# Attention with a routed feed-forward: TensorE's steps of the y chain next to the products of values

## The chip, the core and the metric

The kernel runs on one core of a Trainium2 chip. The time is device microseconds of one execution. Three runs of the kernel before took 559.52, 555.86 and 561.47 us; their median is 559.52 us. A further execution was profiled.

## The reference

The input x has 32 batches of 256 tokens of 128 numbers. The block normalises x to xn and adds two results of xn to x: causal attention with 16 heads of width 8, and a mixture of 8 experts, of which each token takes two within a capacity. The part that matters here is the attention of one batch:

```
qkv = x @ Wqkv.T + bqkv                      # x: xn of 256 tokens
q, k = rotated q, k ; v                      # 16 heads, 8 wide
att  = softmax(causal(q k^T / sqrt(8)))      # 256 x 256 a head
y    = att v
out  = x_in + y @ Wproj.T + bproj + experts(xn)
```

## The kernel before

The work has three phases. In the first all tokens are normalised and projected, and the parts of q and k go to memory in f16. In the last the eight experts run, one unit each, and their rows are added to the output by indirect transfers. Between them is the attention phase, which the change touches.

It runs over 16 pairs of batches, `attend(n, u, h)` on every engine, with `n` the pair and `u`, `h` its parity and half. A pair has four steps `k`; `b_ = k // 2` is the batch in the pair and `s = k % 2` the half of the heads. An *even step* here is one with `s == 0`, an *odd step* one with `s == 1`, and a batch is one of each. The order of the work on each engine is that of the program text, written out by hand; semaphores alone tie the engines together.

In one step TensorE does, in this order: the opening scores of the step (`scores` 0 and 1, banks 0 and 1, L567), a task of maxima for the pair ahead (`max_task`, L576, banks 3 to 5), `scores` 2 (bank 2), the products of values of the *step before* (`weighted_sum`, L587, bank 6), a second task of maxima, `scores` 3 with the third chunks (L593, L594, banks 0 and 1 again), and one or two more tasks of maxima (L602, and L618 in even steps). An f16 score uses array tiles of 64 columns, the products of values fp32 tiles of 32 columns, and the other fp32 work all 128 columns; an fp32 matmul leaves two records in the profile, a transpose one. ScalarE takes three exponentials out of the scores' banks: the first (L714) of banks 0 and 1, the second (L717) of bank 2, the third (L725) of banks 0 and 1 again. The opening scores of a step wait for the third exponential of the step before:

```
need(pe, p_exp, 3 * m)      # L566, ahead of scores 0 and 1
```

VectorE reduces each task of maxima (L941), and a task may start when the reduction two tasks before it is done, as both use the same banks (L495).

What becomes of one batch's products is the y chain. ScalarE copies bank 6 to `y_u` (L722); TensorE transposes it in four pieces into bank 7 (L609); VectorE takes reciprocals of the sums (L956) and normalises to `y_n` (L959); TensorE transposes `y_n` in two pieces (L599, bank 7); ScalarE copies that to `y_t` (L730); TensorE projects it (`w_o`, L572, bank 7 again); VectorE adds the projection to the residual `x_res` (L934). All in bank 7, in turn. In the kernel before, a batch's chain takes its TensorE places so: `y_u` in the even step in which its products end, between the two tasks of maxima that follow the third chunks (L603 to L611), `y_n` in the odd step after that, right behind its third chunks (L595 to L600), and the projection in the even step after that, right behind its opening scores (L569 to L574).

SyncE issues the transfers: the copies of the maxima to memory and back as a row of `qt` (L391, L398), the heads of the pair after next (L394), the load of the residual's input `x_res` (L402) and, when both batches of a pair have their residual, the store of the pair (L405). GpSimd adds the output bias to `x_res` once it has landed (L1032) and then issues some of the indirect transfers that scatter token rows to expert slots (L1084), pair by pair.

## Time and profile before

| | |
|---|---|
| median of three runs | 559.52 us (555.86 to 561.47) |
| the profiled execution | 558.3 us, of which the span from the first to the last instruction is 556.5 us |
| TensorE matmul, busy | 481.2 us, 86% of the span |
| VectorE, ScalarE, GpSimd, busy | 358.4, 315.7, 303.9 us |
| mean granted TensorE clock | 0.95 |

PE is TensorE's matmuls, PEld its weight loads, DVE VectorE, ACT ScalarE, POOL GpSimd, SPq the queue that SyncE issues to. Times are us from the start of the span. In a timeline, consecutive instructions of one line and operation are one row; the second number is the time from the start of the first to the end of the last, and since matmuls are pipelined a row's end overlaps the next row's start. What counts on TensorE is therefore from one row's start to the next row's start. In brackets stands the idle time just before and what ended it. A clock of 1.00 is 2.4 GHz, of 0.50 1.2 GHz; a value between is a mean over a stretch that has both.

### The profile page before, as it was taken

To read this page: it belongs to the slowest core of one execution; us is meant where nothing else is said; L and a number is where in the kernel's file an instruction comes from. 1 tells how busy PE (TensorE), PEld (TensorE's weight loads), DVE (VectorE), ACT (ScalarE), POOL (GpSimd) and SP (SyncE) were. 2 spreads that over 40 slices of the span, in tenths; PEclk is the share of its full clock that TensorE was granted. 3 is DMA by queue.
4 is the path that set the end of the run, shared out by engine and by line. 5 is a ranking of instruction groups with operands and counts; after the bars stand their busy time and mean duration, and the time that the engine had idled before them with its cause. 6 is when DMAs were issued, how large, how long until landed. Compare 5 with 4: busy or idle time off the path is not lost.

```text
span 556.5 us, 25285 instructions
## 1 busy us (share of the span) xinstructions
PE 481.2 (86%) x10598; PEld 363.8 (65%) x10598; DVE 358.4 (64%) x730; ACT 315.7 (57%) x528; POOL 303.9 (55%) x293
## 2 busy tenths in 40 slices
PE   4599999768997999999999999999899987978870
PEld 2354545457785778877778788777778864565660
DVE  7978787778994777777777777777667821212120
ACT  3377777415665676676676666666566685323210
POOL 7578888910000088675476675675457300176775
PEclk9899999956996999999999999999989999999995
DMA  4167878750321214314324323324314113366543
GB/s 132 44 185 203 221 203 222 203 143 4 82 73 31 71 36 107 87 49 105 82 46 111 81 58 97 81 56 105 75 44 111 46 45 112 87 120 135 93 53 28
DMA packets 81936, 53.80 MB, mean 97 GB/s; under 512 B 12301, under 2 KB 78431, under 8 KB 80240
## 3 DMA queue, kind: packets, MB, share of 16 engines
q1 hardware_dynamic: 73136, 48.02, 33.1%
q0 software_dynamic: 8704, 4.32, 6.0%
q8 instruction: 83, 1.36, 1.1%
q14 instruction: 13, 0.11, 0.1%
HBM read 28.80 MB, written 29.95 MB: 106 GB/s over the span
## 4 chain that ended last, share of the span: by engine, by line
PE 66%; ACT 10%; DVE 9%; issue 6%; DMA 5%; POOL 2%; SPq 1%; POOLq 1%; ACTq 0%; DVEq 0%
PE PS L550 14%; PE PS L499 10%; PE PS L528 8%; PE PS L524 7%; PE PS L502 6%; ACT shared L725 5%; PE PS L464 5%; PE PS L637 4%; DMA stages<-slot_rows 4%; PE PS L572 4%; DVE mx L941 4%; ACT xd L662 3%; PE PS L448 3%; PE PS L609 3%; DVE qt L811 2%
## 5 line engine op out<-in xcount | busy, mean ns | idle before, releaser
L941 DVE TENSOR_REDUCE mx<-PS 128x4 f32<-128x1024 f32 (+3 forms) x224 | 202.0, 917 | 79.1 <-PE PS L502 78.5
L1084 POOL DMA_INDIRECT slot_rows<-xd x128 | 124.9, 976 | 41.3 <-issue 41.3
L524 PE MATMUL PS<-qt,kt 128*64 128x64 f16 x2048 | 111.7, 196 | 16.2 <-ACT shared L725 11.4
L499 PE MATMUL PS<-kt,qt 65*64 65x64 f16 (+2 forms) x1536 | 103.4, 232 | 8.7 <-DVE mx L941 8.6
L502 PE MATMUL PS<-kt,qt 128*64 128x64 f16 x2048 | 109.5, 200 | 1.3 <-issue 1.0
L524 PEld LDWEIGHTS PS<-qt,kt 128*64 128x64 f16 x2048 | 90.3, 112 | 22.1 <-issue 15.9
L528 PE MATMUL PS<-qt,kt 65*64 65x192 f16 (+2 forms) x1536 | 103.4, 224 | 0.1
L725 ACT ACTIVATE shared<-PS 128x1024 f32<-128x1024 f32 x64 | 65.5, 1023 | 53.3 <-PE PS L528 53.3
L499 PEld LDWEIGHTS PS<-kt,qt 65*64 65x64 f16 x1536 | 76.7, 114 | 26.9 <-DVE mx L941 13.0
L1032 POOL TENSOR_TENSOR shared<-shared,b_all 128x512 f32<-128x512 f32 x16 | 20.4, 1274 | 134.4 <-DMA shared<-x 134.4
L502 PEld LDWEIGHTS PS<-kt,qt 128*64 128x64 f16 x2048 | 88.1, 114 | 4.7 <-issue 1.9
L714 ACT ACTIVATE shared<-PS 128x1024 f32<-128x1024 f32 x64 | 65.5, 1023 | 41.2 <-PE PS L524 40.4
L550 PE MATMUL PS<-shared,vp 128*32 128x256 f32 (+3 forms) x2048 | 85.7, 308 | 0.8 <-issue 0.8
L528 PEld LDWEIGHTS PS<-qt,kt 65*64 65x64 f16 x1536 | 81.0, 112 | 0.2 <-issue 0.2
L1100 POOL DMA_INDIRECT out<-x_in,meta_i x32 | 49.4, 1545 | 48.5 <-DVE x_in L990 30.6
L550 PEld LDWEIGHTS PS<-shared,vp 128*32 128x32 f32 x2048 | 58.5, 112 | 22.2 <-issue 2.5
L776 DVE SCALAR_TENSOR_TENSOR shared<-PS,b_qk_sb,cf_sb 128x512 f32<-128x512 f32 x64 | 45.1, 740 | 1.6 <-PE PS L464 0.5
L1025 POOL TENSOR_TENSOR parts<-shared,parts 128x512 f16<-128x512 f32 x32 | 36.5, 1162 | 12.5 <-ACT parts L673 12.5
L1022 POOL TENSOR_TENSOR shared<-shared 128x512 f32<-128x512 f32 x32 | 40.0, 1273 | 5.4 <-DVE shared L776 5.1
L717 ACT ACTIVATE shared<-PS 128x512 f32<-128x512 f32 x64 | 38.0, 594 | 8.0 <-PE PS L524 5.6
L990 DVE TENSOR_TENSOR x_in<-PS,meta 128x512 f32<-128x512 f32 x8 | 5.5, 690 | 48.0 <-PE PS L637 48.0
L753 ACT ACTIVATE shared<-PS 128x512 f32<-128x512 f32 x32 | 18.8, 598 | 31.1 <-PE PS L519 28.0
(104 smaller groups left out, 646.1 us busy)
## 6 DMA issues: line engine op xcount, KB each, us to landing
qk_parts<-parts SPq DMA_DIRECT2D x32, 256.0 KB, 2.6
kt<-qk_parts SPq DMA_DIRECT2D x32, 192.0 KB
qt<-qk_parts SPq DMA_DIRECT2D x32, 192.0 KB
x_in<-x SPq DMA_DIRECT2D x16, 256.0 KB, 3.2
qk_parts<-parts SPq DMA_DIRECT2D x32, 128.0 KB, 2.5
shared<-x SPq DMA_DIRECT2D x16, 256.0 KB, 4.1
out<-shared SPq DMA_DIRECT2D x16, 256.0 KB, 4.3
slot_rows<-slot_fill SPq DMA_DIRECT2D x16, 132.0 KB, 3.2
```

The costliest lines, as they stand in the source:

```text
L499: nc.tensor.matmul(view[KQ * s:KQ * s + KQ, j, 0:KQ * chunk], columns(qt[v][b_], OPEN_ROWS, s, pr, chunk, chunk + 1), columns(kt[v][b_], O ...
L502: ins = nc.tensor.matmul(view[KQ * s:KQ * s + KQ, j, KQ * chunk:KQ * chunk + KQ], columns(qt[v][b_], P, s, pr, chunk, chunk + 1), columns( ...
L524: ins = nc.tensor.matmul(dst[KQ * s:KQ * s + KQ, 0:KQ], columns(kt[u][b_], P, s, pr, c, c + 1), columns(qt[u][b_], P, s, pr, c, c + 1), st ...
L528: ins = nc.tensor.matmul(dst[KQ * s:KQ * s + KQ, KQ:T - KQ * c], columns(kt[u][b_], OPEN_ROWS, s, pr, c, c + 1), columns(qt[u][b_], OPEN_R ...
L550: ins = nc.tensor.matmul(dst, vp[b_][:, c, HP // 2 * s + j, :], pe_t[q][:, off:off + T - KQ * c], start=(s == 0 and c == 0), stop=(s == 1 ...
L714: nc.scalar.activation(pe_t[q][:, 0:2 * UNIT], bank(0, 2), ACT.Exp, scale=SCALE).then_inc(p_exp, 1)
L725: nc.scalar.activation(pe_t[q][:, 3 * UNIT:5 * UNIT], bank(0, 2), ACT.Exp, scale=SCALE).then_inc(p_exp, 1)
L776: nc.vector.scalar_tensor_tensor(out=rot[u][:, j, :].rearrange("p (b t) -> p b t", b=2), in0=bank(j).rearrange("p (b t) -> p b t", b=2), s ...
L941: nc.vector.reduce_max(mx[:, b_, pairs[0]:pairs[-1] + 1, chunk], view[:, :, 0:KQ * (chunk + 1)], AX).then_inc(mx_done, 1)
L1022: nc.gpsimd.tensor_tensor(rot[u][:, 2 * s, :], rot[u][:, 2 * s, :], rot[u][:, 2 * s + 1, :], ALU.add).then_inc(sum_done, 1)
L1084: nc.gpsimd.indirect_dma_start(slot_dram, bass.IndirectOffsetOnAxis(ap=xd_i[:, t, ROW + c:ROW + c + 1], axis=0), xd[:, t, 0:ROW], None, bo ...
L1100: nc.gpsimd.indirect_dma_start(a["out"], bass.IndirectOffsetOnAxis(ap=meta_i[u][:, t:t + 1], axis=0), eo[u][:, t, :], None, bounds_check=N ...
```

## The change

On TensorE all three groups of the chain now stand directly ahead of `weighted_sum`, behind `scores` 2. In an even step they are the projection of the batch three behind (`batch_at(n, k, 3)`) and then the transposes of `y_n` of the batch two behind; in an odd step the transposes of `y_u` of the batch one behind. The projection writes the second half of bank 7 (columns 256 to 511), the transposes of `y_n` the first. Counted from the end of a batch's products, `y_u`'s transposes, `y_n`'s transposes and the projection come one, one and two steps later than before.

ScalarE's copy of `y_t` moves from behind the third exponential of an odd step to behind the second exponential of an even step, ahead of the copy of `y_u`. VectorE's residual moves in the even step from between the first and the second reduction to between the second and the third, and waits also for the copy of `y_t` of the next batch, which reads the same bank; the reciprocals and the normalisation move from the end of the even step to the odd step, behind its first reduction. SyncE stores a pair at the first half of the pair after next, and loads `x_res` at the second half of a pair in place of the first. The last projection and the last residual stand behind the loops, and in the pair past the end the first expert's transposes and products come one step later.

```
+def batch_at(n, k, behind):
+    return 2 * n + k // 2 - behind
+def exists(batch):
+    return within(batch, 0, B)
 def pair_of(view, n):
...
                         sp.dma_start(qt[w][b_][D_ROWS:D_ROWS + 1], rows[None]).then_inc(m_in[b_], 16)
-                    if b_ == 0:
-                        if within(n, 0, PAIRS):
-                            need(sp, sum_stored[u], 16 * h)
-                            sp.dma_start(x_res[u], pair_of(x_v, n)).then_inc(xres_in[u], 16)
-                        if within(n, 1, PAIRS + 1):
-                            sp.wait_ge(res_done, 2 * n)
-                            sp.dma_start(pair_of(out_v, n - 1), x_res[w]).then_inc(sum_stored[w], 16)
+                    if b_ == 0 and within(n, 2, PAIRS + 2):
+                        sp.wait_ge(res_done, 2 * n - 2)
+                        sp.dma_start(pair_of(out_v, n - 2), x_res[u]).then_inc(sum_stored[u], 16)
+                    if b_ == 1 and within(n, 0, PAIRS):
+                        need(sp, sum_stored[u], 16 * h)
+                        sp.dma_start(x_res[u], pair_of(x_v, n)).then_inc(xres_in[u], 16)
...
             attend(PAIRS, 0, PAIRS // 2)
+            attend(PAIRS + 1, 1, PAIRS // 2)
             units(sp, load_unit, 2, UNITS)
...
                 pe.wait_ge(p_exp, 3 * STEPS * 2)
-                pe.wait_ge(res_done, 2)
-                pe.wait_ge(yt_done, 3)
+                pe.wait_ge(yn_done, 3)
+                pe.wait_ge(res_done, 1)
+                pe.wait_ge(yt_done, 2)
                 for i in range(2):
...
+            def project(batch):
+                pe.wait_ge(yt_done, batch + 1)
+                for j in range(2):
+                    ins = nc.tensor.matmul(bank(7)[:, T + P * j:T + P * j + P], y_t[:, P * j:P * j + P], w_o[:],
+                                           start=True, stop=True)
+                ins.then_inc(out_ps, 1)
             def weighted_sum(q, b_, s):
...
                         scores(u, b_, s, 1).then_inc(s_ps, 1)
-                    if s == 0 and behind:
-                        pe.wait_ge(yt_done, 2 * n - 1 + b_)
-                        for j in range(2):
-                            ins = nc.tensor.matmul(bank(7)[:, P * j:P * j + P], y_t[:, P * j:P * j + P], w_o[:],
-                                                   start=True, stop=True)
-                        ins.then_inc(out_ps, 1)
                     if ahead:
...
                         scores(u, b_, s, 2).then_inc(s_ps, 1)
+                    if s == 0:
+                        if exists(batch_at(n, k, 2)):
+                            pe.wait_ge(yn_done, batch_at(n, k, 2) + 1)
+                        if exists(batch_at(n, k, 3)):
+                            project(batch_at(n, k, 3))
+                        if exists(batch_at(n, k, 2)):
+                            for j in range(2):
+                                ins = nc.tensor.transpose(bank(7)[:, P * j:P * j + P], y_n[:, j, :], ident)
+                            ins.then_inc(yt_ps, 1)
+                    if s == 1 and exists(batch_at(n, k, 1)):
+                        batch = batch_at(n, k, 1)
+                        pe.wait_ge(yu_done, batch + 1)
+                        need(pe, yt_done, batch)
+                        need(pe, res_done, batch - 1)
+                        for s_ in range(2):
+                            for j in range(2):
+                                ins = nc.tensor.transpose(bank(7)[:, P * (2 * j + s_):P * (2 * j + s_) + P],
+                                                          y_u[:, s_, P * j:P * j + P], ident)
+                        ins.then_inc(ytr_ps, 1)
...
                         third_chunks(u, b_, s).then_inc(s_ps, 1)
-                    if (k == 1 and behind) or (k == 3 and main):
-                        done = 2 * n - 1 if k < 2 else 2 * n
-                        pe.wait_ge(yn_done, done + 1)
-                        for j in range(2):
-                            ins = nc.tensor.transpose(bank(7)[:, P * j:P * j + P], y_n[:, j, :], ident)
-                        ins.then_inc(yt_ps, 1)
                     if ahead:
                         max_task(n + 1, w, hw, b_, 4 * s + 2)
-                    if (k == 0 and behind) or (k == 2 and main):
-                        done = 2 * n - 1 if k < 2 else 2 * n
-                        pe.wait_ge(yu_done, done + 1)
-                        need(pe, res_done, done)
-                        for s_ in range(2):
-                            for j in range(2):
-                                ins = nc.tensor.transpose(bank(7)[:, P * (2 * j + s_):P * (2 * j + s_) + P],
-                                                          y_u[:, s_, P * j:P * j + P], ident)
-                        ins.then_inc(ytr_ps, 1)
-                    if isinstance(n, int) and (n, k) == (PAIRS, 0):
+                    if isinstance(n, int) and (n, k) == (PAIRS, 1):
                         slots_transposed(0, 0, 0)
-                    if isinstance(n, int) and (n, k) == (PAIRS, 1):
+                    if isinstance(n, int) and (n, k) == (PAIRS, 2):
                         pe.wait_ge(p_exp, 3 * STEPS * PAIRS)
...
                 attend(n, n % 2, n // 2)
+            pe.wait_ge(res_done, B - 1)
+            project(B - 1)
...
                         nc.scalar.activation(pe_t[q][:, 2 * UNIT:3 * UNIT], bank(2), ACT.Exp, scale=SCALE).then_inc(p_exp, 1)
+                    if k % 2 == 0 and exists(batch_at(n, k, 2)):
+                        act.wait_ge(yt_ps, batch_at(n, k, 2) + 1)
+                        need(act, out_ps, batch_at(n, k, 2))
+                        nc.scalar.copy(y_t[:], bank(7)[:, 0:T]).then_inc(yt_done, 1)
                     if (k == 0 and behind) or (k == 2 and main):
...
                         nc.scalar.activation(pe_t[q][:, 3 * UNIT:5 * UNIT], bank(0, 2), ACT.Exp, scale=SCALE).then_inc(p_exp, 1)
-                    if (k == 1 and behind) or (k == 3 and main):
-                        done = 2 * n - 1 if k < 2 else 2 * n
-                        act.wait_ge(yt_ps, done + 1)
-                        need(act, out_ps, done)
-                        nc.scalar.copy(y_t[:], bank(7)[:, 0:T]).then_inc(yt_done, 1)
                     if k == 1 and main:
...
+            def add_residual(batch, v, bias_added, b_):
+                dve.wait_ge(out_ps, batch + 1)
+                dve.wait_ge(yt_done, batch + 2 if within(batch, 0, B - 1) else B)
+                dve.wait_ge(xres_done, bias_added)
+                rows = x_res[v][:, 2 * b_:2 * b_ + 2, :]
+                nc.vector.tensor_tensor(rows, bank(7)[:, T:2 * T].rearrange("p (j d) -> p j d", j=2),
+                                        rows, ALU.add).then_inc(res_done, 1)
+            def normalise(batch):
+                dve.wait_ge(ytr_ps, batch + 1)
+                need(dve, yt_ps, batch)
+                v3 = bank(7).rearrange("p (c r) -> p c r", r=CH)
+                v4 = v3[:, :, 0:2 * (DH + 1)].rearrange("p c (s r) -> p c s r", s=2)
+                nc.vector.reciprocal(y_r[:], v4[:, :, :, DH]).then_inc(yr_done, 1)
+                yv = y_n[:].rearrange("p j (c s d) -> p (j c) s d", c=HP, s=2)
+                dve.wait_ge(yr_done, batch + 1)
+                nc.vector.tensor_tensor(yv, v4[:, :, :, 0:DH],
+                                        y_r[:, :, :, None].to_broadcast([P, 2 * HP, 2, DH]), ALU.mult).then_inc(yn_done, 1)
             def attend(n, u, h):
...
                     for t in range(4 * s, (4, TASKS)[s]):
-                        if t == 1 and behind:
-                            dve.wait_ge(out_ps, 2 * n - 1 + b_)
-                            dve.wait_ge(xres_done, n)
-                            rows = x_res[w][:, 2 * b_:2 * b_ + 2, :]
-                            nc.vector.tensor_tensor(rows, bank(7)[:, 0:T].rearrange("p (j d) -> p j d", j=2),
-                                                    rows, ALU.add).then_inc(res_done, 1)
+                        if t == 2 and exists(batch_at(n, k, 3)):
+                            add_residual(batch_at(n, k, 3), (u, w)[b_], n - 1 + b_, 1 - b_)
                         if ahead:
...
                             nc.vector.reduce_max(mx[:, b_, pairs[0]:pairs[-1] + 1, chunk], view[:, :, 0:KQ * (chunk + 1)], AX).then_inc(mx_done, 1)
+                        if t == 4 and exists(batch_at(n, k, 1)):
+                            normalise(batch_at(n, k, 1))
                     if ahead and s == 1:
...
                         nc.vector.transpose(mxt[:, b_, :], mx16[:, b_, :]).then_inc(mt_done, 1)
-                    if (k == 0 and behind) or (k == 2 and main):
-                        done = 2 * n - 1 if k < 2 else 2 * n
-                        dve.wait_ge(ytr_ps, done + 1)
-                        need(dve, yt_ps, done)
-                        v3 = bank(7).rearrange("p (c r) -> p c r", r=CH)
-                        v4 = v3[:, :, 0:2 * (DH + 1)].rearrange("p c (s r) -> p c s r", s=2)
-                        nc.vector.reciprocal(y_r[:], v4[:, :, :, DH]).then_inc(yr_done, 1)
-                        yv = y_n[:].rearrange("p j (c s d) -> p (j c) s d", c=HP, s=2)
-                        dve.wait_ge(yr_done, done + 1)
-                        nc.vector.tensor_tensor(yv, v4[:, :, :, 0:DH],
-                                                y_r[:, :, :, None].to_broadcast([P, 2 * HP, 2, DH]), ALU.mult).then_inc(yn_done, 1)
             sweep(dve, attend, -1, 3, 13, 17)
+            add_residual(B - 1, 1, PAIRS, 1)
```

## Rows read from the trace of the kernel before

**Rows 1.** The page, busy time by engine and the chain that ended last, by engine.

```profile
PE 481.2 (86%) x10598; PEld 363.8 (65%) x10598; DVE 358.4 (64%) x730; ACT 315.7 (57%) x528; POOL 303.9 (55%) x293
...
PE 66%; ACT 10%; DVE 9%; issue 6%; DMA 5%; POOL 2%; SPq 1%; POOLq 1%; ACTq 0%; DVEq 0%
```

**Rows 2.** Stretches: length, busy time and instructions of PE, PEld, DVE, ACT, POOL, then clock, DMA.

```profile
227.53:237.62 10.09, 9.73 (x298) 8.14 (x299) 7.67 (x13) 6.87 (x11) 5.63 (x7) 1.00 0.45 99
...
446.50:455.05 8.55, 7.25 (x186) 5.67 (x187) 2.23 (x6) 6.75 (x11) 1.26 (x1) 1.00 0.13 36
```

**Rows 3.** Timeline of PE, even step: start us, length us, line, operation, count, idle before.

```profile
227.53 0.22 PE L524 MATMUL PS<-qt,kt 128*64 128x64 f16 x2 [0.36 <-ACT shared L725]
...
228.13 0.71 PE L572 MATMUL PS<-w_o_sb,y_t 128*128 128x128 f32 x4
...
228.77 0.27 PE L499 MATMUL PS<-kt,qt 65*64 65x192 f16 x2
...
231.59 0.25 PE L499 MATMUL PS<-kt,qt 65*64 65x192 f16 x2
...
232.15 0.66 PE L609 MATMUL PS<-cf_sb,y_u 128*128 128x128 f32 x4
...
232.73 0.22 PE L499 MATMUL PS<-kt,qt 65*64 65x64 f16 x2
...
233.01 0.20 PE L524 MATMUL PS<-qt,kt 128*64 128x64 f16 x2
```

**Rows 4.** Timeline of PE, the odd step behind it.

```profile
233.54 0.25 PE L499 MATMUL PS<-kt,qt 65*64 65x128 f16 x2
...
236.34 0.44 PE L599 MATMUL PS<-cf_sb,y_n 128*128 128x128 f32 x2
...
236.71 0.25 PE L499 MATMUL PS<-kt,qt 65*64 65x128 f16 x2
...
237.62 0.22 PE L524 MATMUL PS<-qt,kt 128*64 128x64 f16 x2 [0.36 <-ACT shared L725]
```

**Rows 5.** Timeline of ACT in the same batch.

```profile
230.95 0.59 ACT L722 COPY y_u<-PS 128x512 f32<-128x512 f32 x1 [0.65 <-PE PS L550]
...
231.79 1.02 ACT L725 ACTIVATE shared<-PS 128x1024 f32<-128x1024 f32 x1 [0.25 <-PE PS L528]
...
236.46 1.02 ACT L725 ACTIVATE shared<-PS 128x1024 f32<-128x1024 f32 x1 [1.25 <-PE PS L528]
```

**Rows 6.** Timeline of DVE in the same batch.

```profile
229.47 1.23 DVE L941 TENSOR_REDUCE mx<-PS 128x4 f32<-128x1024 f32 x1 [0.73 <-PE PS L502]
...
230.61 0.41 DVE L934 TENSOR_TENSOR shared<-PS,shared 128x256 f32<-128x256 f32 x1
...
231.34 0.69 DVE L941 TENSOR_REDUCE mx<-PS 128x4 f32<-128x512 f32 x1 [0.32 <-PE PS L502]
...
232.26 1.82 DVE L941 TENSOR_REDUCE mx<-PS 128x4 f32<-128x1024 f32 x2 [0.23 <-PE PS L502]
```

**Rows 7.** Timeline of PE, the last pair and the tail behind it.

```profile
455.05 0.22 PE L524 MATMUL PS<-qt,kt 128*64 128x64 f16 x2 [0.84 <-ACT shared L725]
...
463.79 0.71 PE L572 MATMUL PS<-w_o_sb,y_t 128*128 128x128 f32 x4 [1.01 <-ACT y_t L730]
...
464.43 1.29 PE L550 MATMUL PS<-shared,vp 128*32 128x256 f32 x32
...
466.43 0.66 PE L609 MATMUL PS<-cf_sb,y_u 128*128 128x128 f32 x4 [0.71 <-ACT y_u L722]
...
466.92 0.60 PE L511 MATMUL PS<-cf_sb,stages 128*128 128x128 f32 x4
```

**Rows 8.** The page, DMA issues: out<-in, queue, count, size each, median us to landing.

```profile
shared<-x SPq DMA_DIRECT2D x16, 256.0 KB, 4.1
out<-shared SPq DMA_DIRECT2D x16, 256.0 KB, 4.3
```

**Rows 9.** A stretch late in the attention phase, columns as in group 2.

```profile
404.25:411.25 7.00, 7.00 (x160) 5.61 (x162) 4.06 (x7) 4.20 (x7) 4.76 (x5) 0.76 0.32 75
```

## The prediction

> **What bounds the kernel now.** I read four views, from coarse to fine. The page's busy shares and its chain of what ended last [rows 1] put TensorE in front: it is busy for 86% of the span and holds 66% of the chain, more than six times the share of ScalarE or VectorE. The table of stretches [rows 2] then shows what that hides: in one batch of the attention phase TensorE is busy for 9.73 of 10.09 us, but in a batch of the last pair, which has no maxima to compute, for only 7.25 of 8.55 us. In that batch TensorE has nothing to do while it waits. TensorE's timeline of one batch in order [rows 3, 4] shows for what. A batch is an even step (227.53 to 233.01, 5.48 us) and an odd step (233.01 to 237.62, 4.61 us). Each step's opening scores may start only when the third exponential of the step before has been read out. In the odd step that wait is open: 0.36 us of idle time before 237.62, put down to the exponential. In the even step it isn't, and ScalarE's rows [rows 5] say why. From the start of the third exponential to TensorE's next step there are 237.62 - 236.46 = 1.16 us (1.02 us of work and 0.14 us of hand-over). In the even step it starts at 231.79, so TensorE could go on at 232.95, and it does at 233.01: the maxima (231.59, 232.73) and y_u's transposes (232.15) just cover it. So both steps stand at the limit of this loop: **scores of the third chunk, third exponential, next step's scores.** The time of a step is the time from its start to its third exponential, plus 1.16 us, unless TensorE has more than that to do behind the third chunk. Work *ahead* of the third chunk lengthens the step; work *behind* it is free up to that length.
>
> **The change, part by part.** It takes three groups that stood apart (projection; transposes of y_n; transposes of y_u) and puts them directly ahead of the products of values. The products stand ahead of the third chunk. Two of the groups stood behind it, where they were cover.
>
> *Even step.* The projection leaves its place after the opening scores and comes back a few places later, with the two transposes of y_n behind it. Leaving saves its 228.77 - 228.13 = 0.64 us, and the break behind the scores: 0.60 us from 227.53 to 228.13, against 0.53 us for the same scores in the odd step (233.01 to 233.54), so 0.07 us [rows 3, 4]. Coming back costs 0.64 us again, plus the two transposes. Two take 0.37 us (236.34 to 236.71) and four 0.58 us (232.15 to 232.73), so one more costs 0.105 us and two in a group already open 0.21 us. Sum -0.07 - 0.64 + 0.64 + 0.21 = +0.14 us ahead of the third exponential, which stood 4.26 us into the step: 4.26 + 0.14 + 1.16 = 5.56 us, against 5.48 us. Taking y_u's 0.58 us out from behind the third chunk saves nothing: what remains there (0.56 us from 231.59 to 232.15, 0.28 us from 232.73 to 233.01) is under the wait. **Even step +0.08 us.**
>
> *Odd step.* y_u's four transposes come ahead of the products: +0.58 us. y_n's 0.37 us leaves a place where TensorE waited anyway and saves nothing. The third exponential stood at 236.46 - 233.01 = 3.45 us, so 3.45 + 0.58 + 1.16 = 5.19 us, **+0.58 us**.
>
> *What the joining saves or costs.* No row has a transpose directly ahead of the products, but the tail has a projection there: its four matmuls at 463.79, the products at 464.43, again 0.64 us, as ahead of f16 scores [rows 7]. And y_u's transposes followed by transposes of the same shape take 466.92 - 466.43 = 0.49 us instead of 0.58 us. So 0.09 us is lost where the shape changes from 128 to 32 columns, and nothing where it stays. The sums above hold that. If only a change of type cost something, which one join in the tail can't exclude, each step would be 0.09 us shorter. The Trainium skill has a rule that speaks against the change here (TensorEngine Tiling, Key Properties): changing the tiling mode drains the engine. By that rule each new join pays, as in the tail's row, and the batch costs what I have.
>
> *VectorE* [rows 6]. The residual (0.41 us) moves from a gap ahead of the second reduction (231.34) to between it and the third (232.26), and TensorE's first maxima of the odd step need the third's result. In 232.26 + 1.23 = 233.49 and TensorE's start at 233.54 they already meet; the row holds two reductions, 1.23 us is what the first takes as the twin of another 1,024 wide. With 0.41 us behind a reduction of 0.69 us that started at 231.34 the third can't start before 232.3 to 232.45 (back to back, or slightly overlapped as elsewhere), 0.05 to 0.2 us later. The step's start is measured from the same third chunk, so this comes out as TensorE's wait: I take **+0.10 us** (0 to 0.3) in the odd step. The normalisation moves to the odd step, where VectorE has idle time; its results are wanted half a batch later.
>
> *Other engines and queues, at nothing.* ScalarE's copy of y_t comes ahead of its copy of y_u, which waits 0.65 us for the products anyway; y_u's copy of twice the columns takes 0.59 us, so y_t's fits in that wait [rows 5]. Without it the third exponential, queued behind both, would come later by as much. The new waits of TensorE (y_n, y_u, y_t, residual) are for results of a step before. SyncE's store of the output now waits for a residual long done, and the load of the residual's input goes half a pair later on the queue, behind the copies of the maxima; with about 4 us each to land [rows 8] against a need a pair later it is hidden, and so are GpSimd's bias and the scatters queued behind that. If that cover were gone, VectorE's residual would be late, and after it bank 7.
>
> *The sum.* Batch: 0.08 + 0.58 + 0.10 = 0.76 us. 27 batches have all of it (the second of pair 1 to the last of pair 14): 20.5 us. Pair 15 has no maxima, so 2 x (0.14 + 0.58) = 1.4 us. The first three batches get y_u's 0.58 us twice and lose one projection of 0.64 us: +0.5 us. In the tail the projection no longer waits 1.01 us for a copy [rows 7], but the last one waits for a residual of 0.41 us: -0.3 us (-1.0 to +0.4). Total +22.1 us on the profiled execution's 558.3 us: 580.4. That execution lies 1.2 us under the median of the three runs, which would give 581.6. I say **580.5 us**.
>
> **Rivals.** (a) *Joins without a drain:* 0.18 us less a batch, 5 us less in all, 575 us; with no wait on VectorE either 572. For it: most of the joined groups are fp32 throughout. Against: 464.43 in [rows 7]. (b) *Not slower:* TensorE's own work and not the exponential sets the step. Then only its work counts: 5.48 + 0.14 - 0.58 = 5.04 us, and 4.61 - 0.36 (its idle time) - 0.37 + 0.58 = 4.46 us, so 0.59 us less a batch, 17 us less over 29 batches, 541 us. It decides if the third exponential comes back within what is left behind the third chunk, 0.56 + 0.28 = 0.84 us (even) and 237.62 - 0.36 - 236.71 = 0.55 us (odd); it takes 232.95 - 231.59 = 1.36 us. The last pair speaks against it: with no maxima behind the third chunk TensorE stood idle for 0.84 us before 455.05 [rows 7]. (c) *The clock:* TensorE now idles in every step. From 404.25 to 411.25 the granted clock was 0.76 on the mean, part of it at 1.2 GHz, and an even step took 7.00 us [rows 9], 1.5 us more. One step in five so hit would be 11 steps, 16 us more, 597 us. Against: the last pair idles as much (1.30 of 8.55 us) and has 1.00, that is 2.4 GHz, throughout [rows 2].
>
> **How the numbers follow.** My sum 0.78 (574 to 590: -2.7 to +5.4 us for VectorE's wait, 0.7 us either way for the tail, 3 us for how far runs differ), (a) 0.08, (c) 0.08, (b) 0.06. The range is 570 to 590: it takes in (a) and leaves (b) and (c) out. The runs shown lie within 1% of each other, so under that no change can be told: faster 0.05, same 0.04, slower 0.91.
>
> **What would show it.** Right: both steps of the changed kernel have idle time before their opening scores, put down to the third exponential, 1.16 us after its start; even steps near 5.5 us, odd near 5.3 us; TensorE's busy share of a batch falls from 96% to under 90%. Wrong on the joins: products starting 0.1 us after the last transpose. Wrong on VectorE: no wait ahead of the odd step's maxima, or one over 0.3 us. The forecast falls if the third exponential starts earlier in the odd step, or if TensorE goes on sooner than 1.1 us after it.

## The result and the profile after

The changed kernel takes 568.81 us (median of 5, 567.25 to 573.55) beside 558.86 us for the kernel before on the same chip: ratio 1.0224 [1.0175, 1.0274]. It is slower, as forecast, and clear of the noise; whether by more than 2% the interval leaves open. But it is slower by 10 us where the forecast had some 22 us. 580.5 us was too much; 568.8 lies just under the low end of its range.

The page of the changed kernel: busy time (us, share of the span, instructions), the chain that ended last, and TensorE's opening scores (busy, mean ns, idle ahead of it and who ended it).

```profile
PE 475.1 (83%) x10598; PEld 362.2 (63%) x10598; DVE 358.2 (63%) x730; ACT 315.9 (55%) x528; POOL 303.9 (53%) x293
...
PE 65%; ACT 15%; DVE 6%; issue 6%; DMA 4%; POOL 2%; SPq 1%; POOLq 1%; ACTq 0%; DVEq 0%
...
L536 PE MATMUL PS<-qt,kt 128*64 128x64 f16 x2048 | 111.2, 197 | 41.6 <-ACT shared L749 38.8
```

Beside [rows 1], ScalarE has gone from 10 to 15% of the chain and TensorE's busy share from 86 to 83%. The opening scores now wait 38.8 us in all for the third exponential (L749).

One batch in TensorE's timeline of the changed kernel (start us, length us, line, operation, count, idle before). It answers to [rows 3, 4].

```profile
208.03 0.22 PE L536 MATMUL PS<-qt,kt 128*64 128x64 f16 x2 [0.85 <-ACT shared L749]
...
208.51 0.28 PE L511 MATMUL PS<-kt,qt 65*64 65x192 f16 x2
...
209.33 0.71 PE L560 MATMUL PS<-w_o_sb,y_t 128*128 128x128 f32 x4
209.88 0.38 PE L600 MATMUL PS<-cf_sb,y_n 128*128 128x128 f32 x2
210.19 1.29 PE L570 MATMUL PS<-shared,vp 128*32 128x256 f32 x32
...
212.18 0.25 PE L511 MATMUL PS<-kt,qt 65*64 65x192 f16 x2
...
213.47 0.22 PE L536 MATMUL PS<-qt,kt 128*64 128x64 f16 x2 [0.38 <-ACT shared L749]
...
214.14 0.25 PE L511 MATMUL PS<-kt,qt 65*64 65x128 f16 x2
...
214.85 0.66 PE L609 MATMUL PS<-cf_sb,y_u 128*128 128x128 f32 x4
215.44 1.29 PE L570 MATMUL PS<-shared,vp 128*32 128x256 f32 x32
...
218.81 0.22 PE L536 MATMUL PS<-qt,kt 128*64 128x64 f16 x2 [0.85 <-ACT shared L749]
```

ScalarE in the same batch of the changed kernel, beside [rows 5]:

```profile
210.30 0.37 ACT L741 COPY y_t<-PS 128x256 f32<-128x256 f32 x1
211.55 0.58 ACT L746 COPY y_u<-PS 128x512 f32<-128x512 f32 x1 [0.88 <-PE PS L570]
212.39 1.02 ACT L749 ACTIVATE shared<-PS 128x1024 f32<-128x1024 f32 x1 [0.25 <-PE PS L540]
...
217.64 1.02 ACT L749 ACTIVATE shared<-PS 128x1024 f32<-128x1024 f32 x1 [1.96 <-PE PS L540]
```

The even step now takes 213.47 - 208.03 = 5.44 us, the odd step 218.81 - 213.47 = 5.34 us. Both open with idle time that the third exponential ended. The batch is 10.78 us (10.77 in the second trace below; I take that) where it was 10.09 us: +0.68 us, against the +0.76 us of the forecast. So the batch is nearly right, and yet the whole is half. Where the rest went shows in the 24 batches from pair 2's last products to pair 14's. First the kernel before (stretch, length, then busy time of PE, PEld, DVE, ACT, POOL, clock, DMA):

```profile
198.66:448.09 249.43, 237.00 (x7141) 197.19 (x7137) 184.33 (x289) 164.37 (x240) 154.95 (x171) 0.99 0.32 77
```

The changed kernel, and a second set of runs of it (568.36 us, called again below):

```profile
199.41:461.39 261.98, 230.02 (x7138) 193.56 (x7137) 184.58 (x288) 164.27 (x241) 157.01 (x178) 1.00 0.30 73
```

```profile
200.21:460.37 260.16, 229.06 (x7138) 193.16 (x7137) 185.38 (x288) 164.17 (x241) 156.95 (x178) 1.00 0.31 74
```

The kernel before spends 249.43 us on 24 batches that in the regular form would take 24 x 10.09 = 242.16 us: 7.3 us more. The changed one spends 3.5 us more than 24 x 10.77 = 258.48 us, and again 1.7 us. So the kernel before was already paying for something that the changed one pays less of. The waits of TensorE in that stretch (line, releaser: us in total, times, longest) name it. The kernel before:

```profile
PE PS L524 <- ACT shared L725: 8.2, 23, 0.4
PE PS L524 <- issue: 1.6, 3, 1.1
PE PS L550 <- issue: 0.8, 1, 0.8
PE PS L599 <- issue: 0.7, 1, 0.7
PE PS L502 <- issue: 0.6, 2, 0.5
```

The changed kernel, again:

```profile
PE PS L536 <- ACT shared L749: 30.2, 48, 1.1
PE PS L609 <- issue: 0.4, 1, 0.4
```

"Issue" is idle time in which TensorE waited for nothing that the profile shows: 3.7 us before in seven stalls; after, one stall, of 0.4 us here and of 1.2 us in the first trace. I had read no such row.

### The profile page after: what moved, and what is told of

Read it like the earlier page. It is cut to its first block, busy times and chain, and to the rows that moved or that the text cites. A ratio compares the mean times of both kernels' runs of the same rounds, so it can differ in the third digit from the quotient of the medians.

```text
span 571.7 us, 25333 instructions
## 1 busy us (share of the span) xinstructions
PE 475.1 (83%) x10598; PEld 362.2 (63%) x10598; DVE 358.2 (63%) x730; ACT 315.9 (55%) x528; POOL 303.9 (53%) x293
## 4 chain that ended last, share of the span: by engine, by line
PE 65%; ACT 15%; DVE 6%; issue 6%; DMA 4%; POOL 2%; SPq 1%; POOLq 1%; ACTq 0%; DVEq 0%
PE PS L570 14%; ACT shared L749 11%; PE PS L540 8%; PE PS L536 7%; PE PS L511 6%; PE PS L514 5%; PE PS L475 5%; PE PS L657 4%; PE PS L560 4%; PE PS L609 3%; PE PS L459 3%; ACT xd L682 3%; DMA stages<-slot_rows 3%; DVE mx L977 3%; DVE qt L830 2%
## 5 line engine op out<-in xcount | busy, mean ns | idle before, releaser
L536 PE MATMUL PS<-qt,kt 128*64 128x64 f16 x2048 | 111.2, 197 | 41.6 <-ACT shared L749 38.8
L514 PE MATMUL PS<-kt,qt 128*64 128x64 f16 x2048 | 106.7, 200 | 0.2
L749 ACT ACTIVATE shared<-PS 128x1024 f32<-128x1024 f32 x64 | 65.5, 1023 | 73.5 <-PE PS L540 73.4
L511 PE MATMUL PS<-kt,qt 65*64 65x64 f16 (+2 forms) x1536 | 98.8, 229 | 7.8 <-DVE mx L977 7.3
```

Of the source, the lines that this page charges most:

```text
L511: nc.tensor.matmul(view[KQ * s:KQ * s + KQ, j, 0:KQ * chunk], columns(qt[v][b_], OPEN_ROWS, s, pr, chunk, chunk + 1), columns(kt[v][b_], O ...
L514: ins = nc.tensor.matmul(view[KQ * s:KQ * s + KQ, j, KQ * chunk:KQ * chunk + KQ], columns(qt[v][b_], P, s, pr, chunk, chunk + 1), columns( ...
L536: ins = nc.tensor.matmul(dst[KQ * s:KQ * s + KQ, 0:KQ], columns(kt[u][b_], P, s, pr, c, c + 1), columns(qt[u][b_], P, s, pr, c, c + 1), st ...
L749: nc.scalar.activation(pe_t[q][:, 3 * UNIT:5 * UNIT], bank(0, 2), ACT.Exp, scale=SCALE).then_inc(p_exp, 1)
```

## The experiments

All edits are to the changed kernel unless said. "Regular batch" is read from the timeline around 210 us, "mean batch" is the stretch of 24 batches divided by 24.

**Again.** The changed kernel, unchanged, as the base of its comparison.

> The changed kernel once more, for a second trace and as the base of the runs beside it. Loop theory (the third exponential's way back sets each step): a batch again near 10.77 us, against 10.09 us before; about 568 us, ratio 1.02. Hiccup theory (the forecast missed 10 us because TensorE's irregular stalls shrink where it waits anyway): over the 24 batches from pair 3's first to pair 15's first step the mean batch lies less above 10.77 us than before's mean (10.41 us) lies above 10.09 us: under 0.2 us in place of 0.32 us.

Measured 568.36 us, ratio 1.0198 [1.0149, 1.0246]. Regular batch 10.77 us, mean batch 10.84 us.

**One group back behind the third chunk: y_u's transposes.**

```
-  (s == 1) y_u's four transposes                  # ahead of the products
   products; maxima; scores of the third chunk; maxima 4 * s + 2
+  (s == 1) y_u's four transposes
-  if t == 4: normalise                            # VectorE
+  (after the odd step's reductions) normalise
```

> The changed kernel with y_u's four transposes behind the third chunk of the odd step again (behind its last maxima), the normalisation at the end of that step; projection and y_n's transposes stay ahead of the products. Loop theory: the odd step loses 0.59 us (5.33 to about 4.75 us), the even step stays at 5.43 us, a batch 10.2 us, about 17 us less than the changed kernel: near 552 us. Join theory (what counts is how often TensorE changes tile shape): one more break of 0.24 us a batch and nothing saved: 576 us.

Measured 556.85 us, ratio 0.9993 [0.9961, 1.0026]. Regular batch 10.19 us: 0.58 of y_u's 0.59 us is gone, so it was on the path where the change put it. The batch came as expected, the time did not: some 5 us more than the 552 us of the loop.

**The other groups back: projection and y_n's transposes**, with ScalarE's copy of y_t behind the third exponential and the residual one reduction later.

```
-  (s == 0) project; y_n's two transposes          # ahead of the products
   products; maxima; scores of the third chunk; maxima 4 * s + 2
+  (s == 0) project; y_n's two transposes
```

> The changed kernel with projection and y_n's transposes moved behind the third chunk of the even step, y_u's transposes ahead of the odd step's products as in the changed kernel. Loop theory: ahead of the even step's third chunk 0.55 + 0.31 + 0.1 us less; behind it 0.47 + 0.95 + 0.28 = 1.70 us against a way back of 1.28 us, so 0.42 us overhang; the odd step keeps y_u's 0.59 us. Batch about 10.1 to 10.2 us, near 551 us. Join theory: one more break a batch, 576 us.

Measured 553.43 us, ratio 0.993 [0.99, 0.9959]: 2 us over the 551 us expected. Regular batch 10.11 us.

**All three back**, with the copy of y_t in the odd step, the residual ahead of the sixth reduction and the normalisation at the end of the odd step.

```
+  products; maxima; scores of the third chunk; maxima 4 * s + 2
   (s == 0) project; y_n's two transposes
   (s == 1) y_u's four transposes
-  products; maxima; scores of the third chunk; maxima 4 * s + 2
```

> All three groups behind the third chunk: projection and y_n's transposes in the even step, y_u's transposes in the odd step, nothing of the y chain ahead of the products. Loop theory: even step 3.26 + 1.70 = 4.96 us, odd step 3.19 + 1.38 = 4.57 us, batch 9.5 us against 10.09 us before and 10.77 us after the change: 533 to 543 us, faster than both. Join theory: two breaks more than the changed kernel, 14 us more, 583 us.

Measured 548.76 us, ratio 0.9854 [0.981, 0.9898]: faster than both kernels, yet 6 us above the upper end expected of the loop. One batch of it:

```profile
205.21:214.73 9.52, 9.26 (x298) 7.92 (x299) 7.76 (x13) 6.76 (x11) 8.01 (x21) 1.00 0.31 76
```

The regular batch is what the loop says, and the gains add, to 0.01 us: 10.77 - 0.58 - 0.66 = 9.53 us. But only few of its batches are regular: 24 take 242.84 us, 14.4 us more than 24 x 9.52 = 228.48 us. TensorE's waits in those 24 batches:

```profile
PE PS L536 <- ACT shared L749: 6.7, 23, 0.4
PE PS L514 <- issue: 2.1, 3, 1.1
PE PS L536 <- issue: 2.1, 6, 0.7
PE PS L540 <- issue: 1.3, 2, 0.9
PE PS L570 <- issue: 1.1, 2, 0.8
PE PS L511 <- issue: 0.5, 2, 0.3
```

Stalls put down to issue come on five lines, 7.1 us of those that the view lists. Shorter steps have met more of what the kernel before already met.

**The same work twice, ahead and behind.** y_u's four transposes doubled ahead of the products; or, in another kernel, four more behind the odd step's third chunk, into a bank that nothing reads.

```
-  for s_ in range(2):            # twice_ahead
+  for s_ in (0, 1, 0, 1):
```

```
   maxima 4 * s + 2               # twice_behind
+  (s == 1) wait for the second exponential; four transposes of y_u into bank 2
```

> The changed kernel with y_u's four transposes done twice over, one after the other, ahead of the odd step's products (the same values into the same place; only work is added). Loop theory: four transposes in an open group cost 4 x 0.109 us ahead of the third chunk, so the odd step is 0.44 us longer, a batch 11.2 us, 12 to 14 us more than the changed kernel over some 29 batches: about 581 us. Slack theory (TensorE idles over 1.5 us a batch, so added work is hidden somewhere): no change, 568 us.

> The changed kernel with four further transposes of y_u behind the odd step's third chunk, into bank 2, where nothing reads them (added work only). Loop theory: with the maxima's 0.39 us they fill 0.39 + 0.1 + 0.59 = 1.08 us of the 1.38 us that the way back takes, so the step keeps its length: batch 10.77 us, within 2 us of the changed kernel's 568 us. Work theory (TensorE's sum of work counts): 0.68 us a batch more, 20 us, 588 us.

Ahead: 582.85 us, ratio 1.0439 [1.0402, 1.0476], regular batch 11.21 us, +0.44 us. Behind: 569.53 us, ratio 1.0221 [1.0173, 1.027], regular batch 10.78 us. TensorE's wait for the third exponential over 24 batches is 30.3 us ahead, as in the changed kernel; behind it is this:

```profile
PE PS L536 <- ACT shared L755: 15.8, 47, 0.6
```

The extra transposes fill 14 us of waiting and cost nothing. This is the loop shown with the work held equal: ahead of the third chunk it is paid in full, behind it is free.

**The residual in its old place**, between the first and the second reduction.

```
-  if t == 2 and exists(batch_at(n, k, 3)):
+  if t == 1 and exists(batch_at(n, k, 3)):
```

> The changed kernel with VectorE's residual ahead of the even step's second reduction again in place of its third; all else as changed. If the residual in its new place makes the odd step's first maxima wait (0.67 us from the step's start to the maxima in place of 0.47 us plus a hand-over), the odd step loses 0.05 to 0.15 us, a batch 10.65 to 10.72 us, and the kernel 1.5 to 4 us: 564 to 567 us. If the wait is that of the third reduction alone, which starts from its maxima in any case, it stays: 568 us.

Measured 569.34 us, ratio 1.0178 [1.0148, 1.0207]. The odd step's first maxima still come 0.67 us after its opening, as in the changed kernel (214.14 - 213.47). The residual's place cost nothing.

**One more maxima group moved** from the end of the even step to the head of the odd step, on the version with all three back, to shorten the even step.

```
-  max_task(4 * s), then 4 * s + 1, then 4 * s + 2 and, in even steps, 3
+  max_task(3 * s), then 3 * s + 1, then 2 (even) or 5 and 6 (odd)
```

> The kernel with all three groups behind the third chunk, and the last task of maxima of the even step (0.28 us) moved to the head of the odd step, whose own first two tasks move up by one, so that two tasks stand behind its third chunk. Loop theory: behind the even step's third chunk 1.42 us in place of 1.70 us (way back 1.28 us); ahead of the odd step's third chunk the same sum; behind it 1.35 us of 1.38 us. Batch 9.26 us in regular steps against 9.52 us, 7 us less than the kernel with all groups behind, about 541 us. If TensorE's irregular stalls (0.4 us a batch in that kernel) set the floor, nothing: 548 us.

A miss: 558.02 us, ratio 0.9998 [0.997, 1.0025]. Its waits over 24 batches are led by VectorE:

```profile
PE PS L511 <- DVE mx L976: 8.7, 37, 0.3
```

With the work bunched, the maxima wait for VectorE's reductions to free their banks, and the regular batch is 10.03 to 10.3 us. The next bound after the exponential is close.

**What the stalls are.** The page of the changed kernel has the row below among its DMA queues (packets, MB, share of the engines' span). The other pages have 83 packets too, or 84 in the two kernels with the transposes doubled.

```profile
q8 instruction: 83, 1.36, 1.0%
```

Each piece is 16,384 bytes. TensorE has 10,598 matmuls and as many weight loads; with its semaphore and register instructions the trace holds 21,448 records, 83.8 pieces of 256. So TensorE's program, one straight line, seems to arrive in pieces of 256 instructions while it runs; a piece lands every 4.0 to 4.6 us in this phase (median, by kernel). I numbered all of TensorE's records from the start of the trace, from 0: in the stretches of 24 batches every stall over 0.45 us without a semaphore falls on record 193 of a 256, called the 193rd here. Two more kernels put that to the test, both with all three groups back.

```
+  64 transposes of the identity ahead of everything on TensorE       # shift_64
```

```
-  the 128 indirect stores of routed rows and the wait for them       # no_scatter
```

> The version with all three groups back behind the third chunk (548.76 us), with 64 transposes of the identity put in at the very start of TensorE's program, where it waits for its first input; that is 128 instructions more ahead of everything else. In that version TensorE's longest stalls without a semaphore fall on the 193rd record of a piece of 256, counted from the start of its program. If these stalls are the arrival of the program itself, in pieces of 256 instructions, they stay at the 193rd record of the new count and so fall on other lines of the step, 128 records earlier in the work; time 547 to 551 us, 24 batches of 10.0 to 10.2 us on the mean. If they belong to places of the work (a bank, an operand, a line of the step), they stay with the work and fall on the 65th record (193 + 128 - 256) of the new count; time the same.

> The same version without the 128 indirect stores of routed rows (slot_rows<-xd) and without the wait for them; the experts then work on rows that were never sent. That takes the transfers with the smallest packets out of the attention phase, and 125 us of GpSimd's busy time. If the pieces of TensorE's program come late because they share the DMA engines with these transfers, the stalls shrink: the excess over the regular batch, 14.3 us over 24 batches, falls under 7 us, the mean batch from 10.12 to 9.85 us or less, and the time to 538 to 543 us. If the pieces come at their own pace whatever else is moved, the mean batch stays at 10.0 to 10.2 us and the time at 545 to 550 us.

shift_64 took 546.29 us, ratio 0.9819 [0.9753, 0.9884]. Its stalls stay at the 193rd record of the new count. The largest, of 1.97 us from one record to the next, from its timeline:

```profile
234.21 0.22 PE L542 MATMUL PS<-qt,kt 65*64 65x64 f16 x2 [1.77 <-issue]
```

is record 7,873 = 30 x 256 + 193. So they belong to the count of instructions and not to a place in the work. The landings of the pieces say the rest. In the 24 batches of the fourteen traces 60 boundaries have a stall over 0.4 us without a semaphore, and each ends 1.2 to 1.7 us after its piece has landed; where a boundary shows under 0.1 us, its piece landed 1.25 us before it or earlier, by 2.4 us on the median. So TensorE goes on no sooner than 1.2 us after a landing, and stalls where it reaches the boundary before that.

no_scatter took 542.27 us, ratio 0.9753 [0.9713, 0.9793], under the 545 us I had for its second case; but its stalls are as long as before (11.4 us, below), so sharing with these stores is not what delays the pieces. SyncE's transfers, with packets of 64 and 4 bytes among them, went on, so that other traffic delays them isn't ruled out. What else the stores cost in time I didn't follow.

Per kernel, over 24 batches, the time between the 193rd records and the ones before them, beyond the median spacing, without those 193rd records that themselves wait for a semaphore (with them it is 2.9 / 1.8 us for changed / again, 12.4 us for all_back, and 7.3 us for before as it stands):

```
                        regular batch   mean batch   at the 193rd records
twice_ahead                 11.21          11.25           0.6 us
twice_behind                10.78          10.81           1.0
res_early                   10.77          10.87           1.7
changed / again             10.77          10.92 / 10.84   1.5 / 1.1
min_early (below)           10.69          10.75           0.9
u_back                      10.19          10.37           3.4
pn_back                     10.11          10.28           4.7
before                      10.09          10.39           7.3
t3_later                    10.03          10.36           6.5
all_back                     9.52          10.12          11.1
shift_64                     9.52          10.12           9.0
no_scatter                   9.52          10.01          11.4
all_back_min (below)         9.43           9.82           6.4
```

These sums are larger than the issue time of the waits above, which lists longer idle times of the matmuls alone. At batches of 10.7 us and more the stalls nearly vanish; at 10.0 to 10.2 us they are 3 to 7 us, at 9.5 us 6 to 11 us. Within a band the order isn't that of the batches. I read it so: a piece comes in time where TensorE has idle time or slow work before the boundary; shift_64 moves the boundaries in an unchanged batch (11.1 to 9.0 us), and no run changes the batch alone. That pieces arrive late is shown; what paces them is not. In the kernel before the next piece begins to move 0.05 to 3.1 us after a boundary is crossed, while boundaries lie 4.45 us apart on the mean.

**One wait moved.** In the changed kernel the opening scores follow the third exponential's start by 218.81 - 217.64 = 1.17 us into an even step and 213.47 - 212.39 = 1.08 us into an odd one. An even step has a second wait there, for the maxima's row (m_in).

```
-  if s == 0: pe.wait_ge(m_in[b_], 16 * (n + 1))       # ahead of the opening scores
+  (first step of all) the same wait
+  (end of each odd step, ahead of its last maxima) the wait for the next batch's row
```

> The changed kernel with one edit: TensorE waits for the maxima's row of a batch (m_in) ahead of the last maxima of the odd step before, not ahead of the even step's opening scores. In the changed kernel the opening scores come 1.17 us after the third exponential's start into an even step (two waits stand ahead of them) and 1.08 us into an odd step (one wait). If the second wait costs the difference, both come at 1.08 us, the regular batch is 10.68 us in place of 10.77, the time 566 to 567.5 us (24 to 29 batches of 0.09 us less than 568.4 to 569). If the difference has another cause (the maxima ahead of the break, the next batch's operands), the even step still opens 1.17 us after, and the time is that of the changed kernel, within 1 us.

> The same edit in the version with all three groups behind the third chunk (546 to 549 us). If the second wait costs 0.09 us, the regular batch falls from 9.52 to 9.43 us; but a shorter batch has met more stalls at the pieces of TensorE's program, so I expect no more than 1 us of it in the time: 545.5 to 549 us, ratio to before 0.978 to 0.987. If shorter steps were simply shorter, 2.2 to 2.6 us less than that version: 544 to 546.5 us.

min_early: 568.46 us, ratio 1.0169 [1.0088, 1.025], over the 566 to 567.5 us expected and by itself not told apart from the changed kernel. Its timelines settle the reading:

```profile
216.64 1.02 ACT L753 ACTIVATE shared<-PS 128x1024 f32<-128x1024 f32 x1 [1.96 <-PE PS L540]
```

```profile
217.72 0.22 PE L536 MATMUL PS<-qt,kt 128*64 128x64 f16 x2 [0.76 <-ACT shared L753]
```

1.08 us into an even step too, and a regular batch of 10.69 us. The second wait cost 0.09 us, in the batch and not seen in the time. all_back_min: 541.0 us (540.68 to 543.16), ratio 0.9685 [0.9616, 0.9753], the fastest of all. That is lower than either case I wrote down: the batch fell by the 0.09 us (9.43 us), and the stalls at the 193rd records fell as well, where I had expected more of them. How much of that is the moved wait and how much where the 193rd records happen to fall stays open.

## Why the prediction was right in direction and too large in size

**The loop** was right. Both steps have idle time ahead of their opening scores, twice_ahead and twice_behind show the two sides of the third chunk, and ScalarE is the bound that the moved work was pushed onto. Rival (b), 541 us, is dead: work behind the third chunk was free. But one sign that I had named against the forecast did come: into an odd step TensorE goes on 1.08 us after the third exponential's start, sooner than 1.1 us. It is a size and not another path: the 1.16 us was read into an even step, where the second wait stands (min_early).

**Even step:** forecast +0.08 us, measured 5.44 against 5.48 us, -0.04 us. Two savings were larger than I had them. Ahead of the projection's old place 0.60 us had passed [rows 3]; the maxima now follow at 208.51 - 208.03 = 0.48 us, so the break was 0.12 us and not 0.07. And the hand-over into an odd step is 1.08 us, 0.08 us less than the 1.16 us that I took from the other direction [rows 4, 5].

**Odd step:** forecast +0.68 us, measured 5.34 against 4.61 us, +0.73 us. y_u's transposes ahead of the products take 215.44 - 214.85 = 0.59 us, as costed. For VectorE I had +0.10 us and the opening scores now take 0.67 us before the first maxima, against 0.53 us [rows 3, 4]; the size is right and the cause was wrong. It isn't the residual: res_early keeps the 0.67 us. From the maxima behind the even step's third chunk to the odd step's first maxima it is 214.14 - 212.18 = 1.96 us, and it was 233.54 - 231.59 = 1.95 us [rows 3, 4]. That chain through VectorE's third reduction didn't change; TensorE reached the step's start 0.13 us earlier in it, since y_u's transposes no longer stood between.

**The joins:** right, and rival (a) is out, though the time came nearer to its 572 us than to mine. y_n's two transposes take 0.31 us up to the products (0.21 + 0.09 = 0.30 us by the rows), the projection 0.55 us up to transposes of its own shape, 0.09 us less than before a change of shape. The Trainium skill (TensorEngine Tiling, Key Properties) says that a change of tiling mode drains the engine. The trace agrees, with 0.09 us a join; that the time goes into a drain it doesn't show.

**ScalarE and the queues at nothing:** right. y_t's copy (0.37 us) ends ahead of the wait for the products (0.88 us at 211.55), and no wait of TensorE in the 24 batches is put down to a load or a store.

**The clock,** rival (c): false. The granted clock is 1.00 (2.4 GHz) in the 24 batches after, while the kernel before is the one that had a fall [rows 9], which cost it 1.5 us. Its clock fell at 405.1 us, behind a stall of 1.3 us at a 193rd record that ended at 402.61 us. The only other fall in the 24 batches of any trace, of shift_64 at 234.3 us, came right behind its stall of 1.97 us. A stall of 1.63 us in all_back_min has no fall behind it; that the stalls caused the falls isn't tested.

**The sum: the step that failed.** I multiplied the regular batch's difference by 27 and set it on the profiled time, as though the batches of the kernel before were all regular. Stalls stood at nothing in it, without a reason. The profiled executions, before against again (span +12.5 us, forecast +22.1 us; again's profiled execution was 2.5 us over the median of its runs), part into:

```
                                            forecast   measured
up to pair 2's last products                   +2.8      +1.6
24 batches                                    +18.2     +10.7
   of which the regular batch                 +18.2     +16.3    (24 x 0.68)
   stalls and other excess                      0        -5.6    (1.7 - 7.3)
pair 15 and behind                             +1.1      +0.2
```

The mis-sized term is the -5.6 us; the regular batch, 0.68 us in place of 0.76, is the next, -1.9 us. Most of the -5.6 us is the program's arrival: 7.3 us at the 193rd records before, 1.1 us in again. The kernel before also had the clock's fall, 1.5 us, and what is left went the other way by about 2 us, which I can't put down to a row. The numbers stood in rows I had not asked for: 249.43 us over 24 batches is 10.39 us a batch, 0.30 us over the one I took as the pattern. A lengthened batch doesn't add its whole length where stalls shrink with it. The Trainium skill (Runtime: NRT & Kernel Launch, Instruction fetch mechanics) says that instructions come in blocks of 256, loaded by the sequencer's own DMA queue, and that the cost of a boundary is mostly hidden. The pieces of 16,384 bytes agree with the block. The hiding holds for 42 of the 56 boundaries in the 24 batches before, which show under 0.1 us, and not for the sum: single boundaries held TensorE idle for up to 1.77 us, and in all_back they came to 11 us over 24 batches.

## What to carry to other kernels

Find the loop whose last wait sets a step and place independent work on the far side of the instruction that releases it; there it is free up to the wait, and ahead of it every tenth of a microsecond is paid. Before multiplying a regular step by its count, divide the whole stretch by the count: the difference between the mean and the pattern is irregular loss, which was smaller in the kernels with longer batches here and larger in those with shorter ones. A second wait in front of an instruction that a loop waits for may be worth moving ahead, even where it is met: it cost 0.09 us a batch here.

## What the hardware showed that I had not expected

TensorE stalls at fixed counts of its own program: at the 193rd record of 256, 0.4 to 2.0 us at a time from one record to the next, with a piece of 16,384 bytes landed 1.2 to 1.7 us before it goes on, and with 0.6 to 1.7 us over 24 batches in the kernels whose batch was 10.7 us or more. A wait that could stand 1.3 us earlier without holding TensorE still cost 0.09 us ahead of another one. Four more fp32 transposes in an open group cost 0.44 us, 0.11 us each.
